# Rows stage of a graph attention kernel: the low half of its tables subtracted by VectorE instead of GpSimd, x loaded in halves, no loops, and the last head finished in halves

## The chip, the cores and the metric

The kernel runs on one core of one Trainium2 chip. The metric is the time of one execution on the device in microseconds (us). Of three runs of the kernel before, the median is 1517.46 us, the lowest 1508.22 and the highest 1531.58.

## What is computed

One layer of graph attention over 8 graphs of 2048 nodes with 256 features, 4 heads of 64:

```
h  = relu(layernorm(x))                       # x: (8, 2048, 256)
hh = h @ W[head]                              # per head, (2048, 64)
weight[i, j] = leaky_relu(hh[i].a_src + hh[j].a_dst)   # only edge type 1 occurs; no edge: -1e9
dst = softmax(weight) @ hh + bias
out = relu(dst) + hh
out = (out - mean) / sqrt(var + 1e-6) * gamma + beta   # over the 64 of each head
result = x + out
```

The adjacency is 8 x 2048 x 2048 int32. In general it may hold five edge types, each with its own a_src and a_dst; the fast path of the kernel holds where only types 0 and 1 occur and the scores are small, and a verdict at its end says whether the general path has to run. With these inputs it does not.

## The kernel before

The exponential of a leaky relu of a sum s_i + d_j is a product of one factor of i and one of j, with one pair of factors where the sum is positive and another where it is negative. So a head's attention is two sums over the neighbours j, each of a table row: u for the positive ones, v for the others. The tables (`uv`) have 65 columns for each (64 features and the ones that give the denominator) and are f16, high half and low half, since f16 alone is too coarse.

There are five blocks: setup, rows, edges, verdict, general.

**Rows block** (`rows_block`, lines 270 to 763). A batch is one graph: 16 tiles of 128 nodes, 8 pairs of tiles, 4 groups of 4. Each engine has a list `slots(b, q)` of what it does while batch b passes, with b + 1 and b - 1 overlapping it; q = b % 2 picks the buffers. VectorE's and TensorE's lists have 8 slots r, one for a pair; ScalarE's has 16 steps t, two for a slot. `lagging(b, q, slot, lag, slots)` gives the pair that is `lag` slots behind, in this batch or the one before.
- ScalarE: `norm` (L479) normalizes a tile; `copy_h` (L488, 6 steps behind) copies the product out of PSUM; `copy_across` (L497), `exponentials` (L507, L510); `split_hi` (L520, 15 steps behind) writes the f16 high half of pair r into `tables`; `take_deviation` (L471) at step 14 takes the deviations of the next batch, once VectorE has its variances.
- TensorE: transposes a pair (L551), multiplies the pair before it (L562), and turned scores for each second pair (L571).
- VectorE, in slot r: `copy_transposed` (L637), `copy_score` of the pair 2 behind (L654), `make_uv` of the pair 5 behind, two products `whole` in f32 (L665), and small work of the batch (L645, L675, L687 to L718) in slots 0, 3 and 4. The statistics of the next batch's x (`take_stats`, L607, four tiles at a time) stand in slots 2, 3 and, two lots, 4; `take_mean_var` (L613) in slots 3, 4 and 5; `invert_deviation` and `take_shift` (L621, L625) at the end of slot 6.
- GpSimd: at the start of batches 0 to 4 it begins a DMA that casts 512 rows of the adjacency from int32 to bytes (`cast_unit`, L792), and for each pair, 7 slots behind, `split_lo` (L385) subtracts the high half from `whole` and writes the f16 low half.
- SyncE issues the DMAs in order, each behind a wait: x of batch b + 1 whole (2 MB, L404) once batch b - 1 is all normalized; then for batch b - 1 the tables of group 0 (L410, after `lo_done`), h (L417), the scores by rows (L421), the scores turned (L424), the tables of group 1, the sum of h (L441), the tables of groups 2 and 3. A group is 1 MB. `wait_apart` (line 62) is one wait.

`whole` has four buffers: `make_uv` of pair r waits for the low half of pair r - 4. Batches 0 and 1 are written out, 2 to 5 are two rounds of a hardware loop (`all_batches`), 6 and 7 are written out again, and a last short list drains batch 7.

**Edges block** (lines 802 to 1340). 8 x 4 heads, each in 4 passes of 512 target nodes. ScalarE compares (L1027), VectorE makes byte masks (L1157, L1163), TensorE sums table rows through the masks (L1115 to L1123), VectorE adds the parts (L1179, L1189) and finishes a head while the next runs: denominators, bias, relu, mean, variance, scale, gamma (L1195 to L1260). For the last head nothing runs beside it: these eleven operations go one after the other on all 16 tiles, then SyncE stores y (2 MB, L959).

**Verdict block** (lines 1343 to 1374). VectorE takes the greatest byte of the adjacency seen (L1353), GpSimd reduces it and the extremes over the partitions (L1370, L1373), VectorE compares (L1356 to L1365).

Of the kernel before, what the change touches and what calls it, by code (L numbers as in the profile page):

```python
# [30 lines left out]
P = 128  # L31
# [12 lines left out]
STORES = 3  # L44
# [8 lines left out]
def done(n):  # L53

    return n + START + 1
# [34 lines left out]

def build(nc, x, adj, W, a_src, a_dst, bias, gamma, beta, out):
# [11 lines left out]
    score_dram = nc.dram_tensor("score_rows", (batches * nodes, PROJ), F32).ap()  # L103
# [7 lines left out]
    with keep:  # L111
# [17 lines left out]
        column = sb(keep, "column", [P, HEADS], F32)  # L129
        extremes = sb(keep, "extremes", [P, 3, HEADS], F32)  # L130
# [23 lines left out]
        with ExitStack() as early:  # L154
# [3 lines left out]
            x_loaded = [sem(early, f"x_loaded{q}") for q in (0, 1)]  # L158
# [4 lines left out]
                       neg_d, eps, extremes, h_dram, uv_dram, score_dram, scoreT_dram, hsum_dram,  # L163
# [3 lines left out]
                    rho, neg_d, eps, any_edge, turned, beta, xb_dram, betas_dram, ahead, stored)  # L167
        verdict_block(nc, sb, ps, sem, extremes, any_edge, verdict, column)
        general_block(nc, sb, ps, sem, batches, tiles, all_tiles, x_rows, adj_rows, out_rows, h_dram,
                      score_dram, scoreT_dram, ident32, bias_b, gamma_b, beta_b, eps, verdict)  # L170


def setup_block(nc, sb, ps, sem, W, a_src, a_dst, bias, gamma, beta, wx, eps_row, ident32,
# [4 lines left out]
    with ExitStack() as s:  # L178
# [12 lines left out]
        with nc.Block() as block:  # L191

            @block.sync
            def _(sp):
# [4 lines left out]
                sp.dma_start(tile_pairs(xt[0][:]), in_pairs(x_rows[0:tiles * P, :])).then_inc(x_loaded[0], 16)  # L199
# [10 lines left out]
                next_batch = x_rows[tiles * P:2 * tiles * P, :]  # L210
                sp.dma_start(tile_pairs(xt[1][:]), in_pairs(next_batch)).then_inc(x_loaded[1], 16)
# [42 lines left out]
            def _(dve):  # L254
# [5 lines left out]
                dve.wait_ge(x_loaded[0], 16)  # L260
                for t in range(tiles):
                    nc.vector.bn_stats(stats[:, t, :], xt[0][:, t, :])
# [7 lines left out]
def rows_block(nc, sb, ps, sem, batches, tiles, groups, x_rows, adj_rows, wx, ident32, rho, neg_d,  # L270
               eps, extremes, h_dram, uv_dram, score_dram, scoreT_dram, hsum_dram, xt, stats, x_loaded,
# [11 lines left out]
    LO_LAG, NORMED = 7, 8  # L283
# [5 lines left out]
    with ExitStack() as s:  # L289
# [55 lines left out]
        def all_batches(engine, slots_of_batch):  # L345


            for q in (0, 1):
                slots_of_batch(q, q)
            if steps > 2:  # L350
                with engine.Fori(1, steps - 1) as i:
                    for q in (0, 1):
                        slots_of_batch(2 * i + q, q)
            if steps > 1:
                for q in (0, 1):
                    slots_of_batch(batches - 2 + q, q)
            slots_of_batch(batches, 0)
# [4 lines left out]
        with nc.Block() as block:  # L362

            @block.gpsimd
            def _(pool):
# [5 lines left out]
                for one in (*x_loaded, *rows_stored, *uv_stored, sum_stored, *at_loaded):  # L371
                    pool.sem_inc(one, 16 * START)
# [25 lines left out]
                slots(batches, 0)  # L398

            @block.sync  # L400
            def _(sp):
                def load(b, q):
                    rows = in_pairs(x_rows[bass.ds(at(b) * span, span), :])
                    sp.dma_start(tile_pairs(xt[q][:]), rows).then_inc(x_loaded[q], 16)  # L404

# [8 lines left out]
                def store_rows(b, q):  # L414
# [29 lines left out]
                def slots(b, q):  # L444

                    if not (is_at(b, 0) or is_at(b, batches - 1) or is_at(b, batches)):
# [17 lines left out]
                all_batches(sp, slots)  # L464

            @block.scalar
            def _(act):
# [74 lines left out]
                all_batches(act, slots)  # L542

            @block.tensor
            def _(pe):
# [52 lines left out]
                all_batches(pe, slots)  # L598

            @block.vector  # L600
            def _(dve):
                def take_stats(b, q, t):

                    if t == 0:
                        dve.wait_ge(x_loaded[q], 16 * done(b // 2))
# [51 lines left out]
                def make_uv(b, q, t):  # L657
# [4 lines left out]
                    if t % 2 == 0:  # L662
# [6 lines left out]
                        ).then_inc(whole_done, 1)  # L669

# [905 lines left out]
```

## Time and profile before

| | |
|---|---|
| median of 3 runs | 1517.46 us (1508.22 to 1531.58) |
| the profiled execution | 1508.91 us, of which the span from first to last instruction is 1506.9 |
| busy in the span | PE 1356.7 us, DVE 1399.5, ACT 1297.4, GpSimd (POOL) 206.0 |
| mean granted TensorE clock | 0.967 of full speed |
| rows stage | about 24 to 318 us |
| edges stage, TensorE at work | about 333 to 1473 us |
| end of the last store to end of span | about 1497 to 1507 us |

DVE is VectorE, ACT ScalarE, PE TensorE, POOL GpSimd, SP SyncE; a q behind a name is the engine's queue. Busy shares over the whole span say little here, since the stages have different limits; the views have to be read stage by stage. A row of a group of instructions has: line, engine, operation, output <- inputs, partitions x elements and type, count | busy us, mean ns of one | idle us before them, and what ended it. Back-to-back VectorE instructions overlap a little in the record, so the cost of one in a full queue is the distance from start to start.

### The profile page before, as it was taken

How to read it: one execution, taken by the hardware profiler on the slowest of the kernel's cores; microseconds unless marked ns; L12 is line 12 of the kernel's file. 1: busy time of each engine (PE TensorE's matmuls, PEld its weight loads, DVE VectorE, ACT ScalarE, POOL GpSimd, SP SyncE). 2: the span in 40 equal slices, each digit the busy share in tenths (PEclk: the TensorE clock that was granted, in tenths of full speed). 3: DMA queues.
4: the chain of work that ended last, by engine and by line, in shares of the span. 5: the costliest groups of instructions: out<-in, count | busy, mean ns of one | idle time of the engine just before them, and what ended most of it. 6: DMA issues, size and time to landing. Idle time of an engine off the chain costs nothing. (4 is left out here: it accounts for less than half of the span.)

```text
span 1506.9 us, 44170 instructions
## 1 busy us (share of the span) xinstructions
PE 1356.7 (90%) x18864; PEld 1202.6 (80%) x18864; DVE 1399.5 (93%) x2490; ACT 1297.4 (86%) x1231; POOL 206.0 (14%) x154
## 2 busy tenths in 40 slices
PE   4988788919999899999999999999999999999991
PEld 3544444509998899999999999999999999999990
DVE  3989798986997999999999999999999999999995
ACT  2877778759999799999999999999999999999910
POOL 0445445630000010001000100100010001001000
PEclk9999999959999899999999999999999999999996
DMA  7799989982959877987898699779977987965201
GB/s 157 185 298 277 288 282 318 302 254 106 273 95 203 210 171 161 213 235 138 160 181 225 121 205 200 179 133 204 241 139 172 216 213 128 183 167 124 94 2 56
DMA packets 213312, 282.93 MB, mean 188 GB/s; under 512 B 147640, under 2 KB 150080, under 8 KB 200256
## 3 DMA queue, kind: packets, MB, share of 16 engines
q1 hardware_dynamic: 200768, 215.13, 45.8%
q0 software_dynamic: 12352, 65.02, 33.6%
q8 instruction: 148, 2.42, 0.6%
q14 instruction: 44, 0.36, 0.1%
HBM read 271.99 MB, written 142.35 MB: 275 GB/s over the span
## 5 line engine op out<-in xcount | busy, mean ns | idle before, releaser
L1115 PE MATMUL m_ps<-uv,mask 128*128 128x130 f16 x8192 | 1035.5, 220 | 24.9 <-DVE other L1163 24.8
L1027 ACT ACTIVATE bits<-s_row,neg_now 128x2048 int8<-128x2048 f32 x502 | 972.9, 1996 | 8.2 <-DMA s_row<-score_cols 4.1
L1123 PE MATMUL m_ps<-uv,other 128*128 128x130 f16 x7168 | 898.5, 222 | 0.1
L1115 PEld LDWEIGHTS m_ps<-uv,mask 128*128 128x128 fp8e4 x8192 | 806.5, 98 | 54.3 <-issue 54.2
L1123 PEld LDWEIGHTS m_ps<-uv,other 128*128 128x128 fp8e4 x7168 | 699.8, 98 | 0.2 <-issue 0.2
L1157 DVE TENSOR_TENSOR mask<-bits,at 128x1024 int32<-128x1024 int32 x256 | 311.3, 1217 | 9.1 <-DMA at<-edge_pairs 8.9
L1163 DVE TENSOR_TENSOR other<-mask,at 128x768 int32<-128x768 int32 (+1 forms) x256 | 277.6, 1085 | 0.0
L1120 PE MATMUL m_ps<-uv,at 128*128 128x130 f16 x1024 | 201.8, 220 | 0.0
L1118 PE MATMUL m_ps<-minus_v,mask 128*128 128x130 f16 x1024 | 201.4, 219 | 0.0
L562 PE MATMUL h_ps<-wx,normed_t 128*128 128x296 f32 x512 | 149.0, 437 | 30.2 <-DVE score L654 30.2
L385 POOL TENSOR_TENSOR tables<-whole,tables 128x1040 f16<-128x1040 f32 x64 | 143.5, 2244 | 145.5 <-ACT tables L520 145.5
L1179 DVE SCALAR_TENSOR_TENSOR v_part<-m_ps,rho_now,v_part 128x130 f32<-128x130 f32 x512 | 144.4, 344 | 18.1 <-ACT v_part L1038 18.1
L562 PEld LDWEIGHTS h_ps<-wx,normed_t 128*128 128x128 f32 x512 | 97.7, 201 | 60.1 <-DVE score L654 23.1
L665 DVE TENSOR_TENSOR whole<-haug,uv_exp 128x520 f32<-128x520 f32 x128 | 129.8, 1054 | 0.0
L1109 PE MATMUL m_ps<-lone,eps_row 1*128 1x260 f16 x512 | 79.1, 274 | 39.6 <-ACT minus_v L1044 32.4
L792 POOL DMA_DIRECT2D edge_pairs<-adj_dram x32 | 20.2, 630 | 658.7 <-DVE o L1223 654.8
L1038 ACT ACTIVATE v_part<-m_ps 128x520 f32<-128x520 f32 x128 | 74.9, 585 | 39.3 <-PE m_ps L1123 39.3
L1118 PEld LDWEIGHTS m_ps<-minus_v,mask 128*128 128x128 fp8e4 x1024 | 100.8, 98 | 0.0
L1120 PEld LDWEIGHTS m_ps<-uv,at 128*128 128x128 fp8e4 x1024 | 99.8, 97 | 0.0
L1170 DVE TENSOR_TENSOR any_edge<-any_edge,at 128x512 int32<-128x512 int32 x128 | 87.6, 684 | 0.0
L520 ACT ACTIVATE tables<-whole 128x1040 f16<-128x1040 f32 x64 | 69.9, 1092 | 17.6 <-DVE whole L665 17.0
L1109 PEld LDWEIGHTS m_ps<-lone,eps_row 1*128 1x128 bf16 x512 | 37.9, 93 | 58.9 <-issue 40.6
(90 smaller groups left out, 1033.4 us busy)
## 6 DMA issues: line engine op xcount, KB each, us to landing
uv_rows<-tables SPq DMA_DIRECT2D x32, 1040.0 KB, 8.2
uv<-uv_rows SPq DMA_DIRECT2D x32, 1040.0 KB
edge_pairs<-adj_dram POOLq DMA_DIRECT2D x32, 1024.0 KB, 14.9
s_row<-score_cols SPq DMA_DIRECT2D x32, 1024.0 KB, 9.7
h_rows<-haug SPq DMA_DIRECT2D x8, 2080.0 KB
h_own<-h_rows SPq DMA_DIRECT2D x8, 2080.0 KB, 18.3
xt<-x_dram SPq DMA_DIRECT2D x8, 2048.0 KB, 10.0
out_dram<-betas POOLq DMA_DIRECT2D x7, 2048.0 KB, 26.0
```

The source lines that it names most:

```text
L385: nc.gpsimd.tensor_tensor(half_of(r, 1), whole_of(r), half_of(r, 0), ALU.subtract).then_inc(lo_done, 1)
L562: last = nc.tensor.matmul(h_ps[t % 4][:, 0:DIM + PROJ], normed_t[t // 4 % 2][:, k, t % 4 * P:(t % 4 + 1) * P], wx[:, k, :], start=k == 0, ...
L665: nc.vector.tensor_tensor(whole[t // 2 % WHOLES][:, :, t % 2, :].rearrange("p h (k e) -> p h k e", k=2), haug[q][:, t, :, :].unsqueeze(2). ...
L1027: one = nc.scalar.activation(of_node(bits[q][:].bitcast(I8), j), s_row[q][:], ACT.Sign, scale=-1.0, bias=neg_now[q][:, j:j + 1])
L1109: nc.tensor.matmul(sums[:, it, 0:2 * COLS], eps_row[:], lone[q][:].rearrange("o k l e -> o (k l e)"), start=True, stop=False)
L1115: nc.tensor.matmul(sums[:, it, 0:COLS], tile_of(mask[u % 2], j, it), uv[q][:, j, 0:COLS], start=False, stop=False)
L1118: nc.tensor.matmul(sums[:, it, COLS:2 * COLS], tile_of(mask[u % 2], j, it), minus_v[q][:, j, :], start=False, stop=False)
L1120: nc.tensor.matmul(sums[:, it, COLS:2 * COLS], tile_of(at[u], j, it), uv[q][:, j, COLS:2 * COLS], start=False, stop=False)
L1123: last = nc.tensor.matmul(sums[:, it, COLS:2 * COLS], tile_of(other[u % 2], j, it), uv[q][:, j, COLS:2 * COLS], start=False, stop=j == til ...
L1157: nc.vector.tensor_tensor(half_words(mask[u % 2], m), mine, half_words(at[u], m), ALU.bitwise_and).then_inc(masks_done, 1)
L1163: nc.vector.tensor_tensor(half_others(other[u % 2], m), half_others(mask[u % 2], m), half_others(at[u], m), ALU.bitwise_xor).then_inc(othe ...
L1179: last = nc.vector.scalar_tensor_tensor(out=v_part[u % 2][:, it, :], in0=sums[:, 0:COLS], scalar=rho_now[:, UNIT_TILES * u + it, h:h + 1], ...
```

## The change

1. Rows block: `split_lo` moves from GpSimd's list to VectorE's, behind `make_uv`, 8 slots behind and not 7. GpSimd keeps the casts; cast b now waits until the first tile of batch b is normalized.
2. x is loaded in two halves of 1 MB, each with its semaphore. The first half of batch b + 2 is loaded once the first 8 tiles of batch b are normalized, behind the sum of h in SyncE's list; the second half of b + 1 where the whole load was. The statistics move up: lots in slots 0, 1, 2, 3 and means in slots 1 to 4.
3. The scores by rows are not stored (`STORES` is 2); the general path reads the turned ones.
4. The hardware loop becomes a Python loop: all 9 lists are written out.
5. Edges block: the last head is finished in two halves of 8 tiles, the first as soon as passes 0 and 1 are in; y is stored in two halves. The greatest byte and GpSimd's reductions move from the verdict block into VectorE's and GpSimd's lists of the edges block.

```diff
-STORES = 3
+STORES = 2
+def load_x_half(sp, x_rows, xt, x_loaded, b, q, m):
+    tiles = xt[q].shape[1]
+    half = tiles * P // 2
+    rows = slice((2 * b + m) * half, (2 * b + m + 1) * half)
+    sp.dma_start(tile_pairs(xt[q][:, m * tiles // 2:(m + 1) * tiles // 2, :]), in_pairs(x_rows[rows, :])
+                 ).then_inc(x_loaded[q][m], 16)
...
 # setup: x of batches 0 and 1
-                sp.dma_start(tile_pairs(xt[0][:]), in_pairs(x_rows[0:tiles * P, :])).then_inc(x_loaded[0], 16)
+                for m in (0, 1):
+                    load_x_half(sp, x_rows, xt, x_loaded, 0, 0, m)
...
 # rows block
-    LO_LAG, NORMED = 7, 8
+    LO_LAG, NORMED = 8, 8
...
-        def all_batches(engine, slots_of_batch):
-            for q in (0, 1):
-                slots_of_batch(q, q)
-            if steps > 2:
-                with engine.Fori(1, steps - 1) as i:
-                    for q in (0, 1):
-                        slots_of_batch(2 * i + q, q)
...
+        def all_batches(slots_of_batch):
+            for b in range(batches + 1):
+                slots_of_batch(b, b % 2)
...
 # GpSimd
-                def split_lo(b, q, r):
-                    pool.wait_ge(hi_done, done(pairs * b + r))
-                    nc.gpsimd.tensor_tensor(half_of(r, 1), whole_of(r), half_of(r, 0), ALU.subtract
-                                            ).then_inc(lo_done, 1)
                 def slots(b, q):
                     if b < CASTS_AHEAD:
+                        if b > 0:
+                            pool.wait_ge(normed_done, done(tiles * b))
                         cast_unit(nc, pool, adj_rows, edge_dram, edge_cast, b, q)
-                    for r in range(pairs):
-                        at_lo = lagging(b, q, r, LO_LAG, pairs)
-                        if at_lo:
-                            split_lo(*at_lo)
...
 # SyncE
-                    wait_apart(sp, e_copied, done(tiles * b + tiles - 1), passed)
-                    sp.dma_start(in_pairs(score_dram[rows, :]), tile_pairs(score[q][:])
-                                 ).then_inc(rows_stored[q], 16)
...
                         wait_apart(sp, normed_done, done(tiles * b - 1), passed)
-                        load(b + 1, 1 - q)
+                        load_x_half(sp, x_rows, xt, x_loaded, b + 1, 1 - q, 1)
...
                         store_sum(b - 1)
+                    if b < batches - 2:
+                        wait_apart(sp, normed_done, done(tiles * b + tiles // 2 - 1), passed)
+                        load_x_half(sp, x_rows, xt, x_loaded, b + 2, q, 0)
+                    if not is_at(b, 0):
                         for g in range(2, groups):
                             store_uv(b - 1, g)
...
 # VectorE
+                def split_lo(b, q, r):
+                    dve.wait_ge(hi_done, done(pairs * b + r))
+                    nc.vector.tensor_tensor(half_of(r, 1), whole_of(r), half_of(r, 0), ALU.subtract
+                                            ).then_inc(lo_done, 1)
...
                             for t in (2 * at_uv[2], 2 * at_uv[2] + 1):
                                 make_uv(at_uv[0], at_uv[1], t)
+                        at_lo = lagging(b, q, r, LO_LAG, pairs)
+                        if at_lo:
+                            split_lo(*at_lo)
...
-                                if r == min(g + 2, 4):
+                                if r == g:
                                     take_stats(b + 1, 1 - q, 4 * g)
-                                if r == min(g + 3, 5):
+                                if r == g + 1:
                                     take_mean_var(b + 1, 4 * g)
...
 # edges block, GpSimd, behind its last addition
+                pool.wait_ge(byte_done, 1)
+                nc.gpsimd.partition_all_reduce(most..., extremes..., P, bass.bass_isa.ReduceOp.max)
+                nc.gpsimd.partition_all_reduce(top_byte[:], byte[:], P, bass.bass_isa.ReduceOp.max
+                                               ).then_inc(reduced, 1)
+                pool.wait_ge(reduced, 1)
...
 # edges block, SyncE
-                store_y(batches - 1)
+                for m in (0, 1):
+                    sp.wait_ge(y_done, done(heads - 1 + m))
+                    sp.dma_start(half m of out_rows, half m of y).then_inc(y_stored, 16)
...
 # edges block, VectorE, behind the last turn
-                evacuate(passes - 2, batches - 1, slots - 2, HEADS - 1)
                 invert_deviation(n - 1)
                 scale(n - 1)
-                fold(passes - 2, n, slots - 2)
                 times_gamma(n - 1, batches - 1, HEADS - 2)
-                evacuate(passes - 1, batches - 1, slots - 1, HEADS - 1)
-                fold(passes - 1, n, slots - 1)
-                invert_sums(n)
                 add_to_y(n - 1, batches - 1, HEADS - 2)
-                weigh(n) ... add_to_y(n, batches - 1, HEADS - 1)
+                last_half(0)
+                evacuate(passes - 2, batches - 1, slots - 2, HEADS - 1)
+                fold(passes - 2, n, slots - 2)
+                last_variance(0)
+                dve.wait_ge(checked, done(passes - 1))
+                nc.vector.tensor_reduce(byte[:], any_edge[:].bitcast(U8), axis=AX.XY, op=ALU.max
+                                        ).then_inc(byte_done, 1)
+                last_sum(0)
+                evacuate(passes - 1, batches - 1, slots - 1, HEADS - 1)
+                fold(passes - 1, n, slots - 1)
+                last_half(1)
+                last_variance(1)
+                last_sum(1)
```

`last_half(m)` is, on 8 tiles, the reciprocal of the denominators, the division, bias, relu with h, the sum and the centring; `last_variance(m)` sums ScalarE's squares; `last_sum(m)` is the reciprocal of the deviation, the scaling, gamma and the addition to y. ScalarE squares and takes the root in halves too.

## Rows read from the trace of the kernel before

**Rows 1.** the stages in windows: length, then busy us of each engine, clock, DMA.

```profile
core 0: us, PE busy (x) PEld busy (x) DVE busy (x) ACT busy (x) POOL busy (x), PEclk, DMA share, GB/s
53.90:266.60 212.70, 182.95 (x692) 104.43 (x691) 186.01 (x645) 166.73 (x354) 108.30 (x52) 0.95 0.98 285
87.90:125.70 37.80, 32.55 (x118) 18.42 (x117) 30.54 (x110) 28.11 (x61) 18.41 (x10) 0.91 1.02 284
199.10:232.70 33.60, 29.28 (x117) 16.64 (x116) 31.48 (x108) 27.47 (x60) 17.78 (x9) 1.00 0.78 274
266.60:298.80 32.20, 30.59 (x119) 17.07 (x119) 29.62 (x72) 24.57 (x56) 20.00 (x9) 1.00 0.99 301
298.80:317.80 19.00, 1.99 (x7) 0.37 (x5) 16.85 (x23) 7.72 (x11) 13.59 (x6) 0.69 0.77 275
```

**Rows 2.** groups of instructions, the page and VectorE alone in batches 1 to 6.

```profile
L385 POOL TENSOR_TENSOR tables<-whole,tables 128x1040 f16<-128x1040 f32 x64 | 143.5, 2244 | 145.5 <-ACT tables L520 145.5
...
L665 DVE TENSOR_TENSOR whole<-haug,uv_exp 128x520 f32<-128x520 f32 x96 | 91.9, 997 | 0.0
```

**Rows 3.** VectorE in order of time: start, us, instruction, idle before it.

```profile
186.20 1.38 DVE L607 BATCH_NORM_STATS2 stats<-xt 128x6 f32<-128x256 f32 x4
187.50 0.40 DVE L637 TENSOR_SCALAR_CACHE_REDUCE normed_t<-t_ps 128x256 f32<-128x256 f32 x1
...
188.18 0.29 DVE L654 COPY score<-h_ps 128x40 f32<-128x40 f32 x2
188.40 1.29 DVE L665 TENSOR_TENSOR whole<-haug,uv_exp 128x520 f32<-128x520 f32 x2
189.61 0.62 DVE L613 BATCH_NORM_AGGREGATE mean_var<-stats 128x2 f32<-128x6 f32 x8
...
194.19 0.20 DVE L654 COPY score<-h_ps 128x40 f32<-128x40 f32 x1 [0.24 <-ACT haug L488]
195.91 0.20 DVE L654 COPY score<-h_ps 128x40 f32<-128x40 f32 x1 [1.52 <-ACT haug L488]
```

**Rows 4.** VectorE in order of time, beside GpSimd's last subtractions.

```profile
307.06 4.72 DVE L665 TENSOR_TENSOR whole<-haug,uv_exp 128x520 f32<-128x520 f32 x2
```

**Rows 5.** page: VectorE two-input operation on 1024 elements.

```profile
L1157 DVE TENSOR_TENSOR mask<-bits,at 128x1024 int32<-128x1024 int32 x256 | 311.3, 1217 | 9.1 <-DMA at<-edge_pairs 8.9
```

**Rows 6.** VectorE: its waits for x, and its start of batch 4.

```profile
DVE stats L607 <- DMA xt<-x_dram: 6.7, 2, 4.8
...
163.22 0.42 DVE L637 TENSOR_SCALAR_CACHE_REDUCE normed_t<-t_ps 128x256 f32<-128x256 f32 x1 [3.75 <-PE t_ps L551]
```

**Rows 7.** SyncE's queue around the start of batch 4.

```profile
152.33 0.39 SPq L404 DMA_DIRECT2D xt<-x_dram  x1
...
166.64 5.76 SPq L421 DMA_DIRECT2D score_rows<-score  x1
```

**Rows 8.** landings: batch 2 load, all x loads, a batch 4 store.

```profile
DMA to landing us min/median/max: 21.3/21.3/21.3
...
DMA to landing us min/median/max: 9.1/10.0/22.6
...
DMA to landing us min/median/max: 16.1/16.1/16.1
```

**Rows 9.** VectorE and SyncE at the end, and the last store's landing.

```profile
1473.65 1.14 DVE L1179 SCALAR_TENSOR_TENSOR v_part<-m_ps,rho_now,v_part 128x130 f32<-128x130 f32 x4 [1.77 <-ACT v_part L1038]
...
1488.29 1.23 DVE L1260 TENSOR_TENSOR y<-y,scaled 128x1024 f32<-128x1024 f32 x1
...
1489.61 0.40 SPq L959 DMA_DIRECT2D out_dram<-y  x1
...
1497.19 2.29 DVE L1353 TENSOR_REDUCE byte<-any_edge 128x1 f32<-128x2048 uint8 x1 [7.67 <-PEq L890]
...
1503.91 0.17 DVE L1356 TENSOR_SCALAR good<-column 128x4 f32<-128x4 f32 x1 [4.43 <-POOL top_byte L1373]
...
out_dram<-y SPq DMA_DIRECT2D x1, 2048.0 KB, 7.1
```

More of the change, by code:

```diff
@@ L157, in build @@
             stats = sb(early, "stats", [P, tiles, 6], F32)
-            x_loaded = [sem(early, f"x_loaded{q}") for q in (0, 1)]
+            x_loaded = [[sem(early, f"x_loaded{q}_{m}") for m in (0, 1)] for q in (0, 1)]
             setup_block(nc, sb, ps, sem, W, a_src, a_dst, bias, gamma, beta, wx, eps_row, ident32,
@@ L370, in _ @@
                     pool.sem_inc(one, START)
-                for one in (*x_loaded, *rows_stored, *uv_stored, sum_stored, *at_loaded):
+                for one in (*x_loaded[0], *x_loaded[1], *rows_stored, *uv_stored, sum_stored, *at_loaded):
                     pool.sem_inc(one, 16 * START)
@@ L541, in _ @@
                 take_deviation(0)
-                all_batches(act, slots)
+                all_batches(slots)
             @block.tensor
@@ L596, in slots @@
                             sum_of_h(b - 1)
-                all_batches(pe, slots)
+                all_batches(slots)
             @block.vector
@@ L761, in _ @@
                 take_shift(0, 0)
-                all_batches(dve, slots)
+                all_batches(slots)
 def by_partition(rows):
@@ L1005, in _ @@
                     head_window(batches - 1, h, True)
-                store_y(batches - 1)
-                sp.wait_ge(y_stored, 16 * (START + 1))
+                for m in (0, 1):
+                    rows = slice(batches * span - (2 - m) * span // 2, batches * span - (1 - m) * span // 2)
+                    sp.wait_ge(y_done, done(heads - 1 + m))
+                    sp.dma_start(in_pairs(out_rows[rows, :]),
+                                 tile_pairs(y[:, m * tiles // 2:(m + 1) * tiles // 2, :])).then_inc(y_stored, 16)
+                sp.wait_ge(y_stored, 16 * (START + 2))
                 sp.wait_ge(y_added, 16 * ADD_PARTS * (batches - 1))
@@ L1318, in _, with last_half @@
                 n = heads - 1
-                evacuate(passes - 2, batches - 1, slots - 2, HEADS - 1)
+                def last_half(m):
+                    some = slice(m * tiles // 2, (m + 1) * tiles // 2)
+                    h = HEADS - 1
+                    dve.wait_ge(folded, done(passes - 1 - (1 - m) * slots // 2))
+                    nc.vector.reciprocal(rden[:, some], num[:, some, HEAD_DIM]).then_inc(rden_done, 1)
+                    dve.wait_ge(rden_done, done(n + m))
+                    dve.wait_ge(scale_done, done(n - 1))
+                    nc.vector.tensor_tensor(o[:, some, :], num[:, some, 0:HEAD_DIM], over(rden[:])[:, some, :],
+                                            ALU.mult).then_inc(weighted, 1)
+                    dve.wait_ge(weighted, done(n + m))
+                    nc.vector.tensor_tensor(o[:, some, :], o[:, some, :], row_of_head(bias_b, h)[:, some, :],
+                                            ALU.add).then_inc(biased, 1)
+                    dve.wait_ge(biased, done(n + m))
+                    nc.vector.scalar_tensor_tensor(
+                        out=o[:, some, :], in0=o[:, some, :], scalar=0.0,
+                        in1=h_own[:, some, h * AUG:h * AUG + HEAD_DIM], op0=ALU.max, op1=ALU.add
+                        ).then_inc(h_used, 1)
+                    dve.wait_ge(h_used, done(n + m))
+                    nc.vector.tensor_reduce(stat[:, 0, some], o[:, some, :], axis=AX.X, op=ALU.add
+                                            ).then_inc(summed, 1)
+                    dve.wait_ge(summed, done(n + m))
+                    nc.vector.scalar_tensor_tensor(
+                        out=o[:, some, :], in0=over(stat[:, 0, :])[:, some, :], scalar=1.0 / HEAD_DIM,
+                        in1=o[:, some, :], op0=ALU.mult, op1=ALU.subtract).then_inc(centred, 1)
@@ L1428, in _ @@
                         sp.wait_ge(y_stored, 16 * n + 16)
-                        for to, row in ((edge, adj_rows), (source, score_dram), (x_own, x_rows)):
+                        for to, row in ((edge, adj_rows), (x_own, x_rows)):
                             sp.dma_start(to[:], row[rows, :]).then_inc(own_loaded, 16)
+                        with nc.allow_non_contiguous_dma(reason="only in the general path"):
+                            sp.dma_start(source[:], scoreT_dram[:, rows].rearrange("c p -> p c")
+                                         ).then_inc(own_loaded, 16)
                         sp.dma_start(by_head(h_own), h_dram[rows, :].rearrange(
```

111 lines of the change are left out of this document (58 added, 53 removed).

## The prediction

> **What bounds the kernel now.** I read the windows first [rows 1]. The edges stage, some 1150 us of the 1506.9 us span, has TensorE nearly full and the change leaves its loops alone, so I give it nothing. What is left is the rows stage (24 to 318 us) and the last 20 us. In the rows stage the six full batches 1 to 6 take 212.7 us, or 35.5 us each, and VectorE is the busiest engine: 186.0 us of them, against 183.0 for TensorE, 166.7 for ScalarE and 108.3 for GpSimd. Batch 5 is the cleanest: 33.6 us, VectorE 31.5. VectorE is thus the stage's bound, with some 2 us of waiting in each batch, and the change gives it work.
>
> Next, what GpSimd costs VectorE [rows 2 to 4]. One pair of `whole` products takes VectorE 1.21 us from start to start while GpSimd is idle (188.40 to 189.61), but the 96 of them in batches 1 to 6 add up to 91.9 us where 48 x 1.21 = 58 would do, and beside GpSimd's last subtractions one pair takes 4.72 us. So 33.8 us of VectorE's time in those batches is time in which GpSimd's subtraction holds it up.
>
> The waits come third [rows 3, 6]. VectorE is idle 26.7 us in the six batches (212.7 - 186.0): 6.7 for x that has not landed, 3.75 once at the start of batch 4, where the loop goes round; of the rest, the piece that every batch has is before the two scores of the last slot (0.24 and 1.52 us).
>
> **The subtraction.** The nearest row in kind is a VectorE operation with two SBUF inputs on 1024 elements, 1217 ns [rows 5]; a `whole` product is 520 elements in 0.61 us [rows 3]. The line through them puts 1040 elements at about 1.15 us from start to start. Bounds: 0.6 us (if it went at twice the rate) and 2.24 us, what GpSimd takes for it [rows 2]. I take 1.15, since both rows are of this engine and this form: 8 a batch are 9.2 us, 55.2 us in six batches. Against that the 33.8 us go. It waits for nothing: ScalarE has written the high half before it makes the `normed` that the same slot of VectorE begins with. Neither does the product wait for it: pair r + 4 is made in slot r + 9, the subtraction of pair r is in slot r + 8.
>
> The price goes by one element a cycle, and that is also what the Trainium skill says (VectorE: DVE Perf Modes, The perf-mode tier table): two-input operations double their rate only when all operands are 16 bits wide. Here one is f32; by that page the lower bound is out. No row of before has the form itself.
>
> **Waits of VectorE.** The load stalls of 6.7 us were in batches 2 and 4, where the 2 MB load took 21.3 and 22.6 us to land [rows 8]; the half that comes early ends them. With no loop the 3.75 us go. What stays is the last slot: `shift` is made at the end of slot 6, ScalarE then does one `normed`, one copy of h, one high half, a second `normed` and the second copy of h (0.5 + 0.37 + 1.08 + 0.5 + 0.37, about 2.9 us), and VectorE has only a 0.7 us copy to do meanwhile: 2.15 us a batch. The earlier statistics take ScalarE's wait for them away, but this chain starts from VectorE itself. So idle time other than for x goes from 20.0 to 12.9 us, a gain of 7.1. Gain or loss is bounded by 12.9 (all gone) and -7 (nothing gained).
>
> **SyncE's queue, the new wait.** x's second half now stands behind the store of the last tables of the batch before, which waits for the subtraction of pair 7. Before, GpSimd had done that before the last `normed` (the load went out at 152.33 [rows 7]); now it is the last thing in VectorE's slot 7, some 7 us later. The cast, on GpSimd's queue, waits only for the first `normed` and goes out about 5 us ahead of the load. The statistics want this half at the end of slot 2: three copies at 0.68, three pairs of scores at 0.22, three products at 1.21, three subtractions at 1.15, two lots of four statistics at 1.30 and one mean at 0.28 [rows 3], with 0.1 for the batch sum: 12.8 us from slot 0, less 0.5 for issuing, 12.3. Nearest row: a 1 MB store issued while a cast was in flight landed after 16.1 us [rows 8], others of that kind in 14 to 15.5; a 2 MB load without one in 9.1 to 10.0. I take 14.5 and so 2.2 us in each of batches 2, 3 and 4, +6.6; bounds 0 (it lands in 10) and 9.7 each (it takes the 22 us of the worst whole load), +29. Batch 1 has no such store ahead, and batches 5 and 6 no cast. The removed store of scores frees SyncE up to 5.8 us a batch [rows 7], but it was queued behind this load and frees nothing ahead of it: 0 us. The first half of the load after next has four slots to land.
>
> **The rest of the rows stage.** Batch 7 takes no statistics. VectorE's busy 29.6 us hold 19.4 of products; alone 9.7, and 9.2 of subtractions come: 29.1, with TensorE at 30.6 [rows 1]. I take -0.7 off its 32.2. The drain is 19.0 us, VectorE 16.9 busy in it, 13.4 of that products which alone are 6.1, and a 2 us operation held up that is 0.2 alone. With 9.2 of subtractions: 16.9, about 1 of waits, 0.5 for the last store: 18.4, so -0.6. Batch 0 is TensorE's and leaves VectorE idle by a quarter: 0; if that cover were gone, up to 1.3 us for each lot of statistics moved. Two more issues on SyncE's queue ahead of the broadcasts in the setup: +0.5 (0.4 each, one ahead of what the block waits for).
>
> **The end [rows 9].** Ahead of the last addition VectorE gets the byte maximum (2.3) and eleven operations in halves (by the rows on 520 and 1024 elements a second start costs about 0.15: 1.7), and loses the 1.77 us wait at 1473.65, since the first half fills it; ScalarE's part of the second half adds about 0.3. So +2.5. The store that is left is 1 MB, not 2, and the 7.1 us to landing become about 5 (bounds 3.5 and 7.1): -2.1. Behind it the time from 1497.19 to 1503.91 goes, 6.7 us. Sum -6.3. GpSimd's two reductions now run beside VectorE's work.
>
> That is where a rule weighs against the change. In this trace VectorE stood for whole GpSimd operations [rows 4]. By the Trainium skill (SBUF — State Buffer, Who interferes with whom) the port pair is an exclusive lock for a whole instruction, and the trace agrees. If the reductions held it for the 4.4 us that VectorE waited for them [rows 9], the end would gain 1.9 us in place of 6.3.
>
> **Sum.** +55.2 - 33.8 - 6.7 - 7.1 + 6.6 - 0.7 - 0.6 + 0.5 - 6.3 = +7.1 us. The profiled execution took 1508.91 us (span 1506.9, 2 us around it), so 1516. It was 8.5 us under the median of the runs, 1517.46, and near the fastest, 1508.22; a median that lies as far above would be 1524.6. I put the number midway, at 1520.
>
> **Rivals**, each as a time of a profiled execution:
> - *Waits end and x is in time.* The half lands within 12.3 us (-6.6) and the last slot's wait goes too (-12.9): 1496.6. For it: the median load of 2 MB landed in 10.0 us, and ScalarE gets some 4 us of slack before `shift`. Against: the cast is in flight, and the chain from `shift` has none of that slack. 0.24.
> - *x is late by its whole length.* The place is the wait of the statistics in slot 2 of batches 2 to 4; it decides from 12.3 us on. At 22 us it costs 29 in place of 6.6: 1538.5, slower than before. For it: it is behind a store and a cast. Against: it is half as long. 0.13.
> - *GpSimd's reductions hold VectorE at the end.* 4.4 us: 1520.5. 0.10.
> - *The change does not do what it says:* products stay at 997 ns without GpSimd's subtractions, because something else stretches them. The 33.8 us stay: 1550. Against: the 1.21 us pair. 0.04.
>
> My own forecast has 0.49. All but the last lie within 2% (30 us, about what a measurement of this kernel can tell from no change), the second at the edge of it. For slower by over 2%: half of the second and the last, 0.10. For faster by over 2% the subtraction would have to go at the doubled rate (-26 us) on top of the first: 0.03. Same: 0.87. The range runs from the first rival to a little over the second, 1495 to 1545.
>
> **What would show it.** VectorE's L665 at about 0.65 us each; its new subtraction at about 1.2 us, x64; batches 1, 5 and 6 at 36 to 37 us from batch sum to batch sum; an idle stretch before the statistics of slot 2 in batches 2 to 4; no 3.75 us gap at batch 4; the last `y` addition some 2.5 us later against TensorE's end; and no wait for GpSimd after the last store. I am wrong if the subtraction takes clearly less than 1.1 us, if products stay long, or if the clean batches stay at 34 us.

## The result and the profile after

The changed kernel takes 1515.99 us (median of 20 runs, 1514.15 to 1542.62); the kernel before, run beside it, 1508.84 us (1506.16 to 1535.28). The ratio is 1.0067, 95% interval [1.0043, 1.0090]: 7.1 us slower, and well inside 2%. Some runs of either kernel lie 15 us and more above the rest; in the one that was profiled (the changed kernel, 1535.06 us) VectorE waits once, in the edges stage, 20.3 us for a block of the adjacency, so the rows below are of a second execution of the same kernel, of 1515.41 us, whose span is 1513.6.

The stages in windows, columns as in [rows 1]: batches 1 to 6, batch 6 alone, batch 7, and the first 19 us of the drain:

```profile
52.60:281.70 229.10, 185.90 (x703) 103.90 (x702) 210.88 (x691) 168.38 (x359) 1.49 (x3) 0.98 0.83 244
244.80:281.70 36.90, 31.32 (x117) 17.69 (x116) 35.00 (x116) 27.79 (x60) 0.00 (x0) 0.95 0.86 268
281.70:309.40 27.70, 27.70 (x112) 16.08 (x111) 27.60 (x80) 23.55 (x55) 0.00 (x0) 1.00 1.06 338
309.40:328.40 19.00, 2.74 (x8) 0.51 (x7) 16.60 (x31) 7.60 (x11) 0.00 (x0) 0.71 0.94 343
```

VectorE (third busy figure) is at 210.9 of 229.1 us where it was at 186.0 of 212.7, and GpSimd has only its casts left (1.49 us). VectorE's groups in batches 1 to 6, against [rows 2]:

```profile
L658 DVE TENSOR_TENSOR whole<-haug,uv_exp 128x520 f32<-128x520 f32 x96 | 62.1, 686 | 0.0
L666 DVE TENSOR_TENSOR tables<-whole,tables 128x1040 f16<-128x1040 f32 x48 | 59.0, 1229 | 0.0
```

The products fall from 91.9 to 62.1 us, and the subtraction stands there with 59.0. VectorE in order of time, against [rows 3]: one slot of batch 5, in which the subtraction takes 1.15 us from start to start (208.09, 209.31, 210.46), then the statistics of batch 4 that wait for the second half of x, and the last slot of batch 6:

```profile
208.09 1.30 DVE L658 TENSOR_TENSOR whole<-haug,uv_exp 128x520 f32<-128x520 f32 x2
209.31 1.23 DVE L666 TENSOR_TENSOR tables<-whole,tables 128x1040 f16<-128x1040 f32 x1
210.46 1.39 DVE L600 BATCH_NORM_STATS2 stats<-xt 128x6 f32<-128x256 f32 x4
...
183.19 1.41 DVE L600 BATCH_NORM_STATS2 stats<-xt 128x6 f32<-128x256 f32 x4 [1.90 <-DMA xt<-x_dram]
...
276.80 0.20 DVE L647 COPY score<-h_ps 128x40 f32<-128x40 f32 x1 [0.23 <-ACT haug L481]
278.53 0.20 DVE L647 COPY score<-h_ps 128x40 f32<-128x40 f32 x1 [1.53 <-ACT haug L481]
```

VectorE's waits in batches 1 to 6, in all, times, longest, against [rows 6]:

```profile
DVE score L647 <- ACT haug L481: 11.0, 12, 1.5
DVE stats L600 <- DMA xt<-x_dram: 6.2, 3, 2.2
```

SyncE's queue around the start of batch 4, against [rows 7]. The second half of x (168.79) goes out only behind the last two table stores of the batch before, which the queue held for 9.23 us:

```profile
156.71 0.39 SPq L96 DMA_DIRECT2D xt<-x_dram  x1
159.45 9.23 SPq L401 DMA_DIRECT2D uv_rows<-tables  x2
168.79 0.46 SPq L96 DMA_DIRECT2D xt<-x_dram  x1
```

The same queue at the start of the edges stage, the kernel before and after it. VectorE's first compare starts at 320.25 and at 332.14, and `s_row` holds the source scores that the compares read:

```profile
316.11 1.69 SPq L410 DMA_DIRECT2D uv_rows<-tables  x2
323.36 0.36 SPq L931 DMA_DIRECT2D s_row<-score_cols  x1
```

```profile
327.02 2.66 SPq L401 DMA_DIRECT2D uv_rows<-tables  x2
338.82 0.36 SPq L941 DMA_DIRECT2D s_row<-score_cols  x1
```

And what ScalarE and VectorE then wait, the kernel before and after it:

```profile
ACT bits L1027 <- DMA s_row<-score_cols: 4.1, 1, 4.1
352.87 1.13 DVE L1179 SCALAR_TENSOR_TENSOR v_part<-m_ps,rho_now,v_part 128x130 f32<-128x130 f32 x4 [9.25 <-ACT v_part L1038]
...
ACT bits L1041 <- DMA s_row<-score_cols: 7.1, 1, 7.1
367.78 1.13 DVE L1206 SCALAR_TENSOR_TENSOR v_part<-m_ps,rho_now,v_part 128x130 f32<-128x130 f32 x4 [12.34 <-ACT v_part L1052]
```

And the end, GpSimd's two reductions, VectorE beside them, and VectorE after the last store, against [rows 9]:

```profile
1494.39 0.90 POOL L926 PARTITION_ALL_REDUCE most<-extremes  x1 [88.75 <-DVE byte L1405]
1495.20 0.76 POOL L929 PARTITION_ALL_REDUCE top_byte<-byte  x1
```

```profile
1494.31 0.69 DVE L1386 SCALAR_TENSOR_TENSOR scaled<-o,stat 128x512 f32<-128x512 f32 x1
1495.03 0.69 DVE L1390 TENSOR_TENSOR scaled<-scaled,gamma_b 128x512 f32<-128x512 f32 x1
1495.76 0.69 DVE L1394 TENSOR_TENSOR y<-y,scaled 128x512 f32<-128x512 f32 x1
...
1505.25 0.69 DVE L1394 TENSOR_TENSOR y<-y,scaled 128x512 f32<-128x512 f32 x1
1510.66 0.17 DVE L1425 TENSOR_SCALAR good<-column 128x4 f32<-128x4 f32 x1 [4.72 <-PEq L892]
```

The account, between marks on VectorE (the batch sums, the first compare of the edges stage, its last mask), as differences of the two profiled spans:

| stretch | before | after | difference | predicted |
|---|---|---|---|---|
| start to batch 1 | 53.87 | 52.64 | -1.2 | +0.5 |
| batches 1 to 6: VectorE busy / idle | 186.0 / 26.7 | 210.9 / 18.2 | +24.9 / -8.5 | +21.4 / -7.2 |
| batch 7 | 32.2 | 27.7 | -4.5 | -0.7 |
| drain, to the first compare of the edges stage | 21.5 | 22.8 | +1.3 | -0.6 |
| first compare to last mask | 1142.4 | 1144.3 | +1.9 | 0 |
| last mask to end | 44.2 | 37.2 | -7.1 | -6.3 |
| sum | | | +6.7 | +7.1 |

### The profile page after: what moved, and what is told of

Same layout as the page of the kernel before. It is cut to its first block and busy times, and to the rows that moved or that the text cites. A ratio compares the mean times of both kernels' runs of the same rounds, so it can differ in the third digit from the quotient of the medians.

```text
span 1533.2 us, 43682 instructions
## 1 busy us (share of the span) xinstructions
PE 1364.3 (89%) x18864; PEld 1206.7 (79%) x18864; DVE 1423.8 (93%) x2565; ACT 1297.7 (85%) x1233; POOL 63.3 (4%) x90
## 5 line engine op out<-in xcount | busy, mean ns | idle before, releaser
L1184 DVE TENSOR_TENSOR mask<-bits,at 128x1024 int32<-128x1024 int32 x256 | 311.4, 1217 | 28.6 <-DMA at<-edge_pairs 27.7
L1145 PE MATMUL m_ps<-minus_v,mask 128*128 128x130 f16 x1024 | 203.1, 221 | 0.0
L555 PE MATMUL h_ps<-wx,normed_t 128*128 128x296 f32 x512 | 145.8, 429 | 31.1 <-DVE score L647 31.1
L472 ACT ACTIVATE normed<-xt,shift,rstd 128x256 f32<-128x256 f32 x128 | 75.4, 594 | 17.5 <-DVE shift L618 17.5
L658 DVE TENSOR_TENSOR whole<-haug,uv_exp 128x520 f32<-128x520 f32 x128 | 82.9, 688 | 0.3 <-issue 0.2
L666 DVE TENSOR_TENSOR tables<-whole,tables 128x1040 f16<-128x1040 f32 x64 | 78.6, 1230 | 0.0
## 6 DMA issues: line engine op xcount, KB each, us to landing
h_own<-h_rows SPq DMA_DIRECT2D x8, 2080.0 KB, 18.2
```

What stands on the lines that cost most here:

```text
L555: last = nc.tensor.matmul(h_ps[t % 4][:, 0:DIM + PROJ], normed_t[t // 4 % 2][:, k, t % 4 * P:(t % 4 + 1) * P], wx[:, k, :], start=k == 0, ...
L658: nc.vector.tensor_tensor(whole[t // 2 % WHOLES][:, :, t % 2, :].rearrange("p h (k e) -> p h k e", k=2), haug[q][:, t, :, :].unsqueeze(2). ...
L1145: nc.tensor.matmul(sums[:, it, COLS:2 * COLS], tile_of(mask[u % 2], j, it), minus_v[q][:, j, :], start=False, stop=False)
L1184: nc.vector.tensor_tensor(half_words(mask[u % 2], m), mine, half_words(at[u], m), ALU.bitwise_and).then_inc(masks_done, 1)
```

## The experiments

All were timed beside the kernel before. "Span" is that of the profiled execution, and "marks" are those of the table.

**1. The changed kernel once more** (no edit), for an execution without the wait of 20.3 us.

> The changed kernel as it is, for a second profile. The first profile (1535 us) has 27.7 us of waits of VectorE for the transposed adjacency in the edges stage, against 8.9 before. If these belong to the change, they are here too. If they come and go in executions of either kernel, this profile, when its time is near the median of 1516, has about 9 us of them, and the rest of the account stands: batches 1 to 6 in about 229 us (212.7 before), batch 7 in 28 (32.2), last mask to end of span 37 (44).

Measured: 1516.88 us (before 1508.56), ratio 1.0057 [1.0015, 1.0099]. VectorE's waits for the adjacency in the edges stage are 8.0 us in this execution (27.7 in the first, 8.9 in the kernel before), and the stages take what was expected. It is the account above.

**2. The subtraction back on GpSimd, the rest of the change kept.**

```diff
-    LO_LAG, NORMED = 8, 8
+    LO_LAG, NORMED = 7, 8
 # GpSimd, behind the cast of each batch
+                    for r in range(pairs):
+                        at_lo = lagging(b, q, r, LO_LAG, pairs)
+                        if at_lo:
+                            split_lo(*at_lo)
 # VectorE, behind make_uv
-                        if at_lo:
-                            split_lo(*at_lo)
```

> Everything of the change but its first part: the subtraction is GpSimd's again, seven pairs behind. Theory A (VectorE bounds the rows stage, the subtraction costs it 9.2 us a batch and GpSimd's takes only 5.6): batches 1 to 6 fall from 229 us to about 200 (VectorE 31.5 busy and 1.8 idle in each), batch 7 is back at 32, and the time is about 1493. Rival B (what slows the changed kernel is the order of the loads or the unrolled lists, and the move itself gains, as it frees VectorE of GpSimd): batches 1 to 6 stay at 225 or more, 1515 or more.

Measured: 1500.37 us, ratio 0.9937 [0.9904, 0.9970], span 1497.8. So the rest of the change brings some 9 us, and the move takes 16: batches 1 to 6 take 213.0 us with GpSimd and 229.1 with VectorE. It gained less than the 1493 us of the first theory, and VectorE's products in batches 1 to 6 say why:

```profile
L668 DVE TENSOR_TENSOR whole<-haug,uv_exp 128x520 f32<-128x520 f32 x96 | 102.6, 1108 | 0.0
```

Without GpSimd's subtractions they are 62.1, so GpSimd holds VectorE for 40.5 us here, against 29.8 in the kernel before. Fewer waits in between explain this only in part. In the kernel before, the products of a batch add up to 13.9 to 16.4 us, and the lowest sum stands in a batch with 5.4 us of idle time. But where VectorE is idle for 1.9 us in a batch here, they are 17.3 us, and 15.9 and 16.2 in the batches of the kernel before with 2.1 and 2.4 us of idle time. So something else of the change adds about 1 us a batch. The statistics, which stand in other slots of VectorE's list, are a candidate; no run separates them.

**3. The subtraction alone on VectorE, nothing else of the change.** GpSimd's casts wait for the first tile of their batch, as in the change; whole loads, three stores, loop and end as before.

```diff
-    LO_LAG, NORMED = 7, 8
+    LO_LAG, NORMED = 8, 8
 # split_lo from GpSimd's list to VectorE's, behind make_uv
+                        if b > 0:
+                            pool.wait_ge(normed_done, done(tiles * b))
```

> The kernel before with the first part of the change alone: the subtraction on VectorE eight pairs behind, GpSimd with the casts alone; x whole, the loop, the scores by rows and the end are as before. Theory A: VectorE 35 busy, 2 idle in each batch, the loop's 3.75 us stay, and the whole 2 MB load now stands behind VectorE's last subtraction and is wanted within 12 us of its issue: with a cast in flight 21 us to landing, some 9 us of stall in each of batches 2 to 4 and a few elsewhere. 223 + 4 + 27 = 254 us for batches 1 to 6, about 1550. If the load lands in 15: 235, 1531. Rival (the move is free, GpSimd's hold for its own price): 213 and 1509.

Measured: 1568.86 us (six runs, 1557.56 to 1596.19), ratio 1.039 [1.032, 1.046], span 1555.6. The marks put +45.7 us in batches 1 to 6, of which VectorE's busy time is 25.9 (24.9 in the whole change). The rest is waits:

```profile
DVE stats L599 <- DMA xt<-x_dram: 25.6, 6, 8.2
DVE score L646 <- ACT haug L480: 12.7, 17, 1.5
DVE normed_t L629 <- issue: 4.6, 1, 4.6
```

Every one of six batches now waits for x (25.6 us, where the kernel before had 6.7 in two): the whole load sits behind the last table stores. This is the wait that I had priced at 6.6 us for a half. The halves of x are likely what keeps it small in the changed kernel, but the statistics and the stores differ there too, and no run has whole loads with the rest of the change. The row of 4.6 us is the first copy of the loop's second round.

**4. The second half of x one store earlier in SyncE's queue.**

```diff
-                    if 0 < b < batches - 1:
-                        wait_apart(sp, normed_done, done(tiles * b - 1), passed)
-                        load_x_half(sp, x_rows, xt, x_loaded, b + 1, 1 - q, 1)
...
-                        for g in range(2, groups):
-                            store_uv(b - 1, g)
+                        store_uv(b - 1, 2)
+                    if b < batches - 2:
+                        wait_apart(sp, normed_done, done(tiles * b + tiles - 1), passed)
+                        load_x_half(sp, x_rows, xt, x_loaded, b + 2, q, 1)
+                    if not is_at(b, 0):
+                        for g in range(3, groups):
+                            store_uv(b - 1, g)
```

> The second half of x is issued before the store of table group 3, not behind it. Theory A (SyncE's queue holds the load back until VectorE's last subtraction of the batch): the three stalls of 2.2, 1.9 and 1.9 us before the statistics in batches 2 to 4 go, 5.9 us, about 1510. Rival (the load is late because a cast is in flight, wherever it stands): the stalls stay, 1516.

Measured: 1508.54 us, ratio 1.0017 [0.9976, 1.0059], span 1507.0. Batches 1 to 6 fall from 229.1 to 222.5, -6.6 us, and no wait for x is left; the scores' wait is untouched:

```profile
DVE score L649 <- ACT haug L483: 11.0, 12, 1.5
```

**5. `shift` one slot earlier**, so that ScalarE can begin the next batch before VectorE's last slot.

```diff
-                            if r == pairs - 2:
+                            if r == pairs - 3:
                                 invert_deviation(b + 1, 1 - q)
```

> The deviation is inverted and the shift made at the end of VectorE's slot 5, not 6. Theory A (the 0.24 and 1.52 us before the scores of slot 7 are the chain from the shift over two normalized tiles, two copies of h and a high half on ScalarE): 1.76 us go in each of batches 1 to 6, 10.5 us, about 1505. Rival (VectorE only waits elsewhere, for ScalarE's deviation or for TensorE): 1514 or more, and the idle time shows before the reciprocal or the copies.

Measured: 1509.65 us, ratio 1.0023 [0.9974, 1.0071], span 1506.8. VectorE's waits in batches 1 to 6:

```profile
DVE stats L600 <- DMA xt<-x_dram: 10.1, 3, 3.6
DVE score L647 <- ACT haug L481: 0.7, 1, 0.7
```

The wait for the last scores goes from 11.0 to 0.7, and 3.9 us of it come back as the wait for x, 6.2 to 10.1, since VectorE arrives earlier at a transfer that does not. Batches 1 to 6 fall from 229.1 to 221.4, -7.7 us. I had expected 1505 and forgotten that.

**6. Both, 4 and 5.**

> The changed kernel with both repairs: the second half of x ahead of table group 3 in SyncE's queue, and the shift at the end of slot 5. With the shift early alone, batches 5 and 6 took 35.0 us but batches 2 to 4 took 38.4, as the stalls for x grew from 2.2 to 3.6 us. Theory A (the two repairs are of different waits, and VectorE's busy 35 us is what is left): all six at 35.0 to 35.2 us, 211 us for 229, about 1499. Rival (the load cannot land earlier once VectorE is quicker): batches 2 to 4 stay above 36.5, 1504 or more.

Measured: 1498.51 us (before 1507.9), ratio 0.9928 [0.9903, 0.9952], span 1497.9. Batches 1 to 6:

```profile
52.07:264.01 211.94, 183.09 (x702) 103.69 (x702) 209.77 (x691) 170.09 (x362) 1.50 (x3) 0.98 0.89 264
```

-17.2 us against the change, more than -6.6 and -7.7 together, and nearly all of VectorE's idle time in them (18.2 to 2.2). This version is faster than both kernels, by 0.7% than the kernel before. VectorE is now busy for 99% of them, so that only less work on it would shorten them.

**7. Both, with the subtraction on GpSimd** (the edits of 2, 4 and 5).

> The same two repairs with the subtraction on GpSimd. There batches 1 to 6 took 35.5 us each, VectorE 33.1 busy, of which 17.1 products, and 1.8 us of waits for the scores of slot 7. Theory A (the move costs what VectorE's busy time says, with either order): 33.7 us each, 202 us, about 1487, 12 us under the version on VectorE. Rival (with the waits gone GpSimd's hold grows and takes the gain back): 35 us each, 1497 or more.

Measured: median 1491.62 us, span 1490.1, ratio 0.9932 [0.9891, 0.9973]. Seven of its twelve runs lie between 1489.7 and 1491.9, some 8 us under experiment 6; the other five, at 1504.6 to 1510.1, are why the ratio is no better than that of experiment 6. Batches 1 to 6 and the products in them:

```profile
54.42:257.50 203.08, 178.52 (x698) 100.91 (x697) 200.90 (x643) 167.93 (x355) 104.20 (x52) 1.00 0.96 286
```

```profile
L670 DVE TENSOR_TENSOR whole<-haug,uv_exp 128x520 f32<-128x520 f32 x96 | 104.0, 1123 | 0.0
```

With all waits gone on either side this is the bare comparison: 203.1 us with GpSimd, 211.9 with VectorE. The move exchanges 41.7 us of being held up (104.0 - 62.3, the products of experiment 6) for 55.2 us of own work; that leaves 13.5. Short operations that GpSimd stretches as well take 4.6 of it (six `neg_d` of 0.975 us here, 0.2 on the VectorE version), which gives the 8.9 between the two windows.

**8. The last head in halves and the verdict's work moved, alone on the kernel before.**

```diff
 # edges_block and verdict_block as changed, rows_block as before
-                evacuate(passes - 2, batches - 1, slots - 2, HEADS - 1)
...
+                last_half(0)
+                evacuate(passes - 2, batches - 1, slots - 2, HEADS - 1)
+                fold(passes - 2, n, slots - 2)
+                last_variance(0)
...
+                last_half(1)
+                last_variance(1)
+                last_sum(1)
```

> The kernel before with the end of the change alone: last head in halves, y stored in halves, greatest byte and GpSimd's reductions beside the last head. Both profiles of the changed kernel have 37.2 us from the last mask to the end of the span, for 44.2. Theory A (the end stands by itself): 37.2 here too, rows and edges stages as before, 7 us off, 1501.5. Rival (the end's gain is an effect of the stages before it): no gain, 1508.

Measured: 1503.88 us (before 1507.9), ratio 0.9976 [0.9943, 1.0009], which alone doesn't exclude no gain; span 1500.4. Last mask to end falls from 44.2 to 39.5 us, -4.7, and not by 7.1. `y` is complete 29.5 us after the last mask, and the store is waited for 4.70 us, both as in the changed kernel. So the work of the end is as long as in the changed kernel (34.2 us from the last mask to VectorE's first comparison in both), and the difference lies behind that comparison: from it (1495.11) to the end of the span 5.3 us pass here. Every version has one of two such lengths: 2.9 to 3.0 us in the kernel before, the changed kernel and experiments 4, 5 and 6, and 5.2 to 5.5 us in experiments 2, 3, 7, 8 and 9. No record fills it, and no run explains it. It goes neither with the subtraction's engine nor with the new end alone.

**9. The loop written out, alone on the kernel before.**

```diff
-            if steps > 2:
-                with engine.Fori(1, steps - 1) as i:
-                    for q in (0, 1):
-                        slots_of_batch(2 * i + q, q)
+            for i in range(1, steps - 1):
+                for q in (0, 1):
+                    slots_of_batch(2 * i + q, q)
```

> The kernel before with one edit: the hardware loop over batches 2 to 5 is written out as a Python loop, everything else (GpSimd's subtraction, the whole loads of x, three stores, the end) as before. Theory A (the prediction's term): the 3.75 us wait of VectorE at the start of batch 4 is the loop's own and goes, nothing else moves: the time falls by 3 to 4.5 us, a span near 1503, a median near 1504.5, ratio 0.997; the row of VectorE's first copy of batch 4 has no wait of that length. Rival: the wait at batch 4 is the pipeline's own (ScalarE and TensorE behind after the late x of batch 4) and comes back without the loop: time unchanged within 1 us and a wait of 3 us or more is still there at the start of batch 4.

Measured: the median of twelve runs is 1516.8, since six of them lie at 1523.4 to 1530.3; the other six lie at 1506.3 to 1510.2, where most of those of the kernel before lie (median 1508.5). Ratio 1.0048 [1.0008, 1.0089]. So no gain is seen in the whole time. The wait of 3.75 us at batch 4 is gone, and the stretch that ends with it falls from 38.2 to 34.5 us; the next one grows from 35.2 to 37.9, because the statistics now wait longer for x (1.87 before):

```profile
172.06 1.40 DVE L606 BATCH_NORM_STATS2 stats<-xt 128x6 f32<-128x256 f32 x4 [5.04 <-DMA xt<-x_dram]
```

Over batches 1 to 6, 212.7 becomes 212.0. VectorE's first comparison at the end does come 4.7 us earlier than in the kernel before, but only 0.7 of that arises in these batches, and 2.5 us are lost again behind it (experiment 8). The first theory has the wait right and its worth wrong; the rival has the worth right, for another reason.

## Why the prediction was right, and where it was not

The forecast, a difference of +7.1 us between profiled executions, was met: the medians of runs side by side differ by 7.1, the spans by 6.7. The number itself, 1520, came out 4 us high because I had moved it halfway to the median of only three runs, 1517.46, which more runs put at 1508.84. That the sum is so close is luck: VectorE's busy time came out 3.5 us higher than I said, the drain and the edges stage 1.9 each, and against that batch 7 came out 3.8 us lower, the start 1.7, the idle time 1.3 and the end 0.8. The start is not resolved: its mark lies between 51.1 and 54.4 us over the profiles of all versions.

**The subtraction: right.** 1.15 us from start to start, as the line through [rows 3, 5] had it. By experiment 2 the move is the cause of the loss: +16 us as made. Experiment 3 agrees in sign, but 18.9 us of its loss are waits for x, which the whole loads bring. The lower bound, half the time, is out; the rule of the Trainium skill that excluded it (VectorE: DVE Perf Modes, The perf-mode tier table) agrees with the 1229 ns record of this form.

**The products: mis-sized, -33.8 predicted, -29.8 measured.** The step that failed set 91.9 us, a sum of records, against 48 x 1.21 = 58 us, a distance from start to start. Records of neighbours overlap: the unhindered pairs also add up to 62.1. The two bases differ by 4 us. That is the whole error, and it accounts for the 3.5 by which VectorE's busy time rose more than I said.

**x's second half: right.** Waits of 2.24, 2.08 and 1.90 us in three batches (6.2) against 3 x 2.2. The load went out at 168.79 and the statistics were ready for it at 181.3, 12.5 us on, where I had 12.3; it took 14.4 against 14.5. Experiment 4 takes precisely this away, -6.6. The rival that x is late by its whole length did not come true for a half; a whole load behind the same stores costs VectorE 8.0 and 8.2 us in two batches and 2 to 2.7 in the other four (experiment 3).

**The last slot: right in kind.** 0.23 + 1.53 = 1.76 us a batch against 2.15, with the chain from `shift` as its cause: experiment 5 moves `shift` and the wait is gone. So the first rival (all waits end, 1496.6) failed on both its conditions, and experiment 6, which supplies both, lands at 1498.5. The gain of 7.1 us in idle time other than for x came out at 8.0 (20.0 to 12.0), but not made up as I said. The kernel before had 11.4 us of waits for TensorE's transposed tiles, of which I named only the 3.75 at the loop. None is left in the changed kernel, and none in experiment 2, so the rest of the change ends them and not the move. The wait for the scores rose from 7.4 to 11.0 us. The kernel before, batches 1 to 6:

```profile
DVE normed_t L637 <- PE t_ps L551: 11.4, 5, 3.8
DVE score L654 <- ACT haug L488: 7.4, 12, 1.5
```

**The loop: the wait right, its worth not.** I booked 3.75 us. Experiment 9 shows that in the kernel before 2.7 of them are given back in the next batch, where x is waited for. What the loop is worth in the changed kernel no run shows.

**Batch 7 and the drain: both wrong, in opposite directions.** For batch 7 I put the floor at TensorE's 30.6 busy us [rows 1]. But at the mark TensorE still had 3.1 us of batch 6's matmuls to do (1.1 in the changed kernel), and that window counts them. From the end of one batch's turned scores to the end of the next one's, the kernel before and after it, it does the same 114 matmuls in 28.6 and 28.4 us:

```profile
269.66:299.84 30.18, 28.57 (x114) 16.23 (x114) 28.13 (x69) 22.51 (x49) 17.87 (x8) 1.00 0.97 302
282.77:311.19 28.42, 28.42 (x114) 16.23 (x114) 28.32 (x79) 22.48 (x52) 0.00 (x0) 1.00 1.08 344
```

So TensorE is the floor of this batch, 2 us lower than I put it, and the changed kernel reaches it: TensorE's 1.6 us of waiting for VectorE are gone, and so are VectorE's 2.5 us of waits for TensorE, which I kept. I also priced one 2.07 us operation (L718) that GpSimd held up only in the drain, though the same stands in batch 7, where it is now 0.15. In the drain the last subtractions come at its very end (3.52 us for three), with no work beside them.

**The edges stage: +1.9 us that I had put at nothing.** Its loops are untouched, but its start is not. The last table stores now wait for VectorE's last subtraction, and SyncE's next load of source scores stands behind them: it goes out 6.7 us after the first compare (338.82 - 332.14), before 3.1 (323.36 - 320.25). ScalarE's next compare and VectorE's first addition then wait about 3 us longer each (4.1 and 9.25 us before, 7.1 and 12.34 after). In experiment 2, with GpSimd's subtractions, these waits are back at 4.0 and 9.3. From first compare to last mask, all versions with the subtraction on VectorE take 1144.2 to 1144.8 us (the first, longer profile left out), and those with GpSimd 1140.7 to 1142.4. The forecast had 0.5 us for the last store in the drain, and nothing past it.

**The end: right, -7.1 against -6.3.** The last addition comes 2.6 us later (2.5 said), the wait for the store falls from 7.67 to 4.72 (-2.1 said), the rest from 9.7 to 2.9 (-6.8; 6.7 said). This took for granted that the last 3 us of the span stay as they are, which holds for these two kernels, but not for five of the eight other versions (experiment 8). The rival that GpSimd's reductions hold VectorE is refuted for reductions of this size (12 values and 1 a partition): they run 0.90 and 0.76 us from 1494.39 on, and VectorE's three two-input operations beside them keep their 0.69 us and a distance of 0.72. The rule beside which I put it (the Trainium skill, SBUF — State Buffer, Who interferes with whom) has a VectorE instruction with two SBUF inputs contend with a GpSimd instruction that reads SBUF. The trace agrees for GpSimd's subtraction (4.72 us for a pair of products that is 1.21 alone) and shows no such hold for these reductions.

## What to carry to other kernels

An engine that is held up by its neighbour's work pays only for what collides: taking that work over costs its whole length on the engine that bounds the stage, here 55 us of work in six batches against 30 to 42 of hold. When a producer becomes later, follow every in-order queue that waits for it, past the stage's end too, and look at what stands behind: a load of x and a load of the next stage here. And remove waits in pairs: one removed alone handed part of its gain to the next (3.9 of 10.3 us in experiment 5), and together they gave more than their sum (17.2 us in batches 1 to 6 against 6.6 and 7.7).

## What the runs showed of the hardware that I had not expected

- GpSimd's hold on VectorE isn't a fixed price of its subtractions. With the same 48 of them it was 29.8, 32.4, 40.5 and 41.7 us (kernel before, experiments 9, 2 and 7). VectorE's idle time fell in the same order (26.7, 23.6, 14.6 and 2.2 us) but doesn't settle it: a batch's products are 17.3 us both with 1.9 us of idle time (experiment 2) and with 0.4 (experiment 7).
- GpSimd's two small partition reductions did not slow VectorE's two-input operations at all; beside its subtractions a pair of products took up to 4.72 us that is 1.21 alone.
- A store of 1 MB was waited for 4.7 us, one of 2 MB 7.7: half the size did not halve the wait.
- The end of the span follows VectorE's first comparison by 2.9 to 3.0 us in some versions and by 5.2 to 5.5 in others, with the same comparisons behind it; what decides it is open.
